# Order of work in an attention step: score pairs side by side, maxima in pairs

### Which function is being tuned?

```python
Q, K = apply_rope(Q, 0), apply_rope(K, 0)
scores = jnp.einsum('bkgtd,bksd->bkgts', Qg, K) * scale
scores = jnp.where(causal, scores, jnp.finfo(scores.dtype).min)
attn = jax.nn.softmax(scores, axis=-1)
out = jnp.einsum('bkgts,bksd->bkgtd', attn, V)
...
x = x + _L0_attn_ref(_layernorm(x, axis=-1), ...)
x = x + _L0_ffn_ref(_layernorm(x, axis=-1), ...)
```

### What was edited?

In each step the list places the two score pairs of the next step next to each other, followed by half of the step's maxima, then the values, then the other half. Before, a quarter of the maxima stood between the two score pairs, a half between the second pair and the values, and a quarter behind the values.

```diff
@@ -176,13 +176,11 @@
         take_later(start[m], ("shift", STEPS[m + 1][0]) if more and STEPS[m + 1][1] == 0 else ())
         if more:
             order.append(("score", m + 1, 0))
-        take_maxima(start[m], q, u)
-        if more:
             order.append(("score", m + 1, 1))
-        take_maxima(start[m] + q, 2 * q, u)
+        take_maxima(start[m], 2 * q, u)
         if m:
             order.append(("values", m - 1))
-        take_maxima(start[m] + 3 * q, q, u)
+        take_maxima(start[m] + 2 * q, 2 * q, u)
         if m in STEPS_TO:
             take(u - 1, start[m])
```

### What does the profiler show before the change?

How to read it: one execution, slowest core, us unless ns; L and a number is a source line. 1 busy time by engine, 2 the same in 40 slices (tenths; PEclk the granted TensorE clock), 3 DMA queues, 4 the chain that set the end, 5 groups by cost and what they waited for, 6 DMA issues and landing times.

```text
span 787.5 us, 12869 instructions
## 1 busy us (share of the span) xinstructions
PE 715.8 (91%) x4221; PEld 356.4 (45%) x4222; DVE 563.7 (72%) x1550; ACT 415.2 (53%) x638; POOL 162.5 (21%) x262
## 2 busy tenths in 40 slices
PE   5587789898999999999999998979999999999994
PEld 4365533333333333423333332433367667777772
DVE  7876879798998898898889776766225844444427
ACT  1577853464766566576566764658733322222220
POOL 4000131201010101010010101001100057777730
PEclk8777879999999999999999998999999999999996
DMA  6000000000000000000000000000086023333428
GB/s 206 1 1 1 1 3 2 1 2 1 1 2 27 2 0 1 1 1 1 28 2 1 1 2 1 2 1 0 29 328 139 1 68 101 106 100 100 104 87 282
DMA packets 15001, 34.30 MB, mean 44 GB/s; under 512 B 2475, under 2 KB 9291, under 8 KB 14731
## 3 DMA queue, kind: packets, MB, share of 16 engines
q1 hardware_dynamic: 8323, 19.19, 7.4%
q0 software_dynamic: 4512, 12.33, 5.2%
q10 hardware_dynamic: 2112, 2.10, 0.8%
HBM read 23.05 MB, written 10.35 MB: 42 GB/s over the span
## 4 chain that ended last, share of the span: by engine, by line
PE 71%; DVE 15%; ACT 5%; issue 5%; DMA 1%; POOL 1%; SPq 0%; DVEq 0%; POOLq 0%; ACTq 0%
PE ps L1377 16%; PE ps L1337 14%; PE ps L1362 11%; PE ps L1452 7%; DVE part L1047 5%; PE ps L1485 5%; PE ps L1265 3%; PE ps L1209 3%; ACT probs L749 3%; DVE unread L1051 2%; PE ps L1313 2%; PE ps L1303 2%; PE ps L1400 2%; PE ps L1228 2%; PE ps L1438 1%
## 5 line engine op out<-in xcount | busy, mean ns | idle before, releaser
L749 ACT ACTIVATE probs<-ps 128x1024 f32<-128x1024 f32 (+3 forms) x320 | 269.2, 896 | 169.2 <-PE ps L1362 168.6
L1047 DVE TENSOR_REDUCE part<-ps 128x1 f32<-128x512 f32 x384 | 254.5, 686 | 42.9 <-PE ps L1337 39.3
L1337 PE MATMUL ps<-big 96*128 96x512 bf16 (+3 forms) x640 | 208.0, 364 | 18.5 <-DVE part L1047 9.1
L1362 PE MATMUL ps<-big 99*128 99x512 bf16 (+3 forms) x640 | 167.6, 352 | 2.9 <-ACT probs L749 2.3
L1377 PE MATMUL ps<-probs,V 128*32 128x512 f32 (+3 forms) x1280 | 152.8, 550 | 7.9 <-POOL probs L585 7.9
L1337 PEld LDWEIGHTS ps<-big 96*128 96x128 bf16 x640 | 61.5, 99 | 189.2 <-DVE part L1047 89.4
L1051 DVE CUSTOM_DVE_ANT_0 unread<-ps,maskq 128x128 f32<-128x128 f32 (+3 forms) x256 | 120.4, 484 | 18.4 <-PE ps L1337 15.4
L1362 PEld LDWEIGHTS ps<-big 99*128 99x128 bf16 x640 | 57.6, 99 | 63.1 <-ACT probs L749 22.4
L568 POOL CAST M<-neg 128x16 bf16<-128x16 f32 x16 | 4.0, 252 | 348.0 <-DVE neg L1059 348.0
L585 POOL TENSOR_SCALAR_AFFINE_SELECT probs<-probs 128x512 f32<-128x512 f32 x64 | 40.3, 634 | 149.7 <-ACT probs L749 149.7
L1452 PE MATMUL ps<-big,probs 128*128 x188 | 63.4, 459 | 0.0
(11 more groups left out here) (164 smaller groups left out, 713.7 us busy)
## 6 DMA issues: line engine op xcount, KB each, us to landing
big<-wgu SPq DMA_DIRECT2D x1, 5632.0 KB
xn<-ys SPq DMA_DIRECT2D x16, 256.0 KB, 5.1
big<-wdn SPq DMA_DIRECT2D x1, 2816.0 KB
x_sb<-x SPq DMA_DIRECT2D x4, 512.0 KB, 6.1
xd<-xn ACTq DMA_DIRECT2D x4, 512.0 KB, 3.0
out<-x_sb SPq DMA_DIRECT2D x8, 256.0 KB, 3.9
big<-shift_rows SPq DMA_DIRECT2D x64, 3.0 KB
probs<-xd,tok_i POOLq DMA_INDIRECT x47, 2.8
```

The costliest lines, as they stand in the source:

```text
L749: act.activation(probs[:, m % PSLOT, 2 * h:2 * h + 2, lo:CW], ps[:, SCB + 2 * h:SCB + 2 * h + 2, lo:CW], ACT.Exp, scale=SCALE).then_inc(ex ...
L1047: dve.tensor_reduce(part[:, u % DEEP, hh, r, k:k + 1], src, AX.X, ALU.max).then_inc(ring_used, 1)
L1337: pe.matmul(bank[:, 0:w], Qs[0:KROW, GH * g + hh, t:t + P], Ks[0:KROW, g, CW * k:CW * k + w], start=True, stop=True).then_inc(ring_ready, 1)
L1362: s = pe.matmul(ps[:, SCB + 2 * h + q, lo:CW], Ks[0:SROW, g, P * j:P * j + P], Qs[0:SROW, GH * g + 2 * h + q, CW * c + lo:CW * (c + 1)], s ...
```

### How long did it take before?

| what | value |
|---|---|
| median of 3 runs | 792.98 us (792.54 to 793.29) |
| the profiled execution | 789.32 us, span 787.5 us |
| TensorE (PE) busy | 715.8 us, 91% |
| VectorE (DVE) busy | 563.7 us, 72% |
| ScalarE (ACT) busy | 415.2 us, 53% |
| chain that ended last | PE 71%, DVE 15%, ACT 5%, issue 5% |
| mean granted clock of TensorE | 0.949 |

### Did it help?

The edit cost 2.9% of the run time.

The changed kernel takes 815.13 us (median; 814.31 to 817.6) against 792.76 us: slower, by a ratio of 1.0288 (95% interval 1.0268 to 1.0308), some 22 us. The forecast was 793 us.

A forecast was written before the change was run, and what follows sets the result against it. In the attention stretch TensorE, VectorE and ScalarE share one list of steps, two of them alternating as the limit. Moving two maxima was to sum to 0 on the path, giving 793 us, range 789 to 798 us.

The forecast's parts named there:

- One maximum moves behind the score pairs and one across the values, so the sum on the path is 0: Attention steps: two maxima change place, no instruction is added or removed; effect on the path to the end 0.
- four gaps between maxima: Attention steps: gaps between issues of maxima go from 0.65, 0.22, 1.21, 0.65 to 0.22, 1.21, 0.22, 1.08 us.
- three banks cover these gaps: Between TensorE's maxima and VectorE: longest gap stays 1.21 us, two maxima on VectorE; three banks cover it before and after.
- Stalls of VectorE at one place are exchanged for as many at another: VectorE in the attention stretch: stalls only change place, sum 0; the two waits may shift a few us either way.
- a regular step with four maxima: Full attention step: TensorE needs 2.73 us, VectorE 2.42 us for four maxima before other work, ScalarE 1.94 us.
- The second score pair keeps a positive slack behind ScalarE: Second score pair: comes 0.22 us sooner, at 3.16 us; the exponentials it needs are done after 2.37 us.
- if the waits for ScalarE grow, 797.5 us: Scores behind short diagonal steps: waits grow 0.22 us each, 9 us lost at most, half likely; slower overall had chance 0.34.

### Why was the prediction wrong?

**The main cause.** The change moved work that its diff does not name. The argument of `take_maxima` is not only a share of a step, it also dates the splits (GpSimd's five small operations on a unit's finished maxima), and from that date the list places each unit's shift (the transposes on TensorE that need them). Seven shifts came one step earlier, six of them with two maxima in place of seven behind their split, and TensorE, which takes its list in order, stood still for GpSimd at six of the seven: 10.3 us in six waits of 1.55 to 2.06 us. With the seven shifts put back a step later and everything else as changed, the kernel took 804.0 us (beside 791.6 us for the kernel before) instead of 815.1, so half of the 22 us, about 11, goes with them. With the seven shifts moved early in the old order and nothing else, it took 798.9 us against 791.6. The Trainium skill says in "Trainium Architecture — The Big Picture", section "Inside one NeuronCore", that each engine has its own instruction stream and that they synchronize only through semaphores; the trace agrees in that VectorE went on with two maxima while TensorE stood 1.55 us before a shift at 409.8 us, and then itself stood 0.86 and 0.82 us for TensorE.

**One maximum moves behind the score pairs and one across the values, so the sum on the path is 0.** This is the step that failed. The forecast took the effect from the lines of the diff and not from the lists that the program writes, in which seven shifts stand one step earlier and 11 of 640 maxima one step off. It put this term at nothing; it measured 11 us. It also had one move the wrong way round: it said that a maximum comes from behind the values to ahead of them, but three stood ahead and one behind before, and two and two after, so one went from ahead to behind. Its four gaps between maxima (0.22, 1.21, 0.22 and 1.08 us) are nevertheless those of the real order. That three banks cover these gaps holds in most full steps, which lasted as long as before within 0.2 us, and TensorE's matmuls waited 8.3 us for VectorE's banks where they had waited 9.1.

**Stalls of VectorE at one place are exchanged for as many at another.** Not so. With the shifts at their old steps the changed order still costs 1.43% (804.0 us, interval 1.08 to 1.79%). VectorE's wait for maxima grew between 104 and 610 us of the profiles, from 39.3 and 14.4 us (two kinds of maximum) in the kernel before

```profile
DVE part L1047 <- PE ps L1337: 39.3, 79, 3.9
...
DVE unread L1051 <- PE ps L1337: 14.4, 27, 2.2
```

to 55.9 and 21.9 us in the changed one, with shifts early:

```profile
DVE part L1045 <- PE ps L1335: 55.9, 84, 4.1
...
DVE unread L1049 <- PE ps L1335: 21.9, 45, 3.7
```

and it was still 50.7 and 25.6 us with the shifts put back:

```profile
DVE part L1062 <- PE ps L1352: 50.7, 84, 4.1
...
DVE unread L1066 <- PE ps L1352: 25.6, 51, 3.3
```

So 53.7 us became 77.8 us, and it was 76.3 us with the shifts put back: nearly all of VectorE's added idle time comes with the order of scores, maxima and values. How much of it lies on the path to the end is not shown. The forecast argued from a regular step with four maxima. In the 64 steps that open a unit or are cut short by the diagonal the score pairs are short or the maxima many. The changed order in them alone cost 5 to 7 us (784.8 us against 779.8 us, in kernels with late shifts where GpSimd takes ready masks of diagonal blocks ahead of its splits), at nearly the same mean clock. In the 96 other steps it cost as much in the medians (785.6 us), but two executions at the same mean clock, 0.948, took 783.9 us in the old and 783.2 us in the changed order of them.

**The second score pair keeps a positive slack behind ScalarE; if the waits for ScalarE grow, 797.5 us.** They grew little: TensorE's scores waited 5.1 us for exponentials where they had waited 2.3, and the weight loads of the scores 22.2 us where they had waited 22.4. Taken directly this is 3 of the 22 us; the forecast had put this rival at 4.5 us.

**The clock, which the forecast left out.** From 87 to 700 us TensorE was granted the lower of its two levels (1.2 GHz) for 27.3 us before and for 54.6 us after. One such stretch began 1.4 us behind the shift at 409.8 us, before which TensorE had stood 1.55 us: the window from 411 to 415 us has a granted clock of 0.57, between neighbours at 1.00 (columns: stretch, us, PE, PEld, DVE, ACT and POOL busy with counts, clock, DMA share, GB/s).

```profile
400.00:411.00 11.00, 8.86 (x53) 2.62 (x52) 9.57 (x33) 5.52 (x7) 1.21 (x5) 1.00 0.00 1
411.00:415.00 4.00, 4.00 (x17) 1.02 (x16) 2.11 (x5) 1.70 (x2) 0.63 (x1) 0.57 0.01 3
415.00:420.00 5.00, 4.71 (x33) 1.46 (x32) 4.19 (x11) 2.60 (x4) 1.27 (x2) 1.00 0.00 0
```

In it the values of one step (eight matmuls of probabilities by V) took 1.93 us, against 1.06 us at full clock. Behind the other five of the six new waits, as long or longer, the clock stayed at its full level for the next 24 us and more. "TensorE: Matmul & The Clock Gate" of the Trainium skill, section "Part 1: The HAM clock gate", puts it that "the default state is throttled, and activity releases the throttle"; the trace agrees in part: the lower level came behind one of six like waits. If all of the 27.3 us more had been TensorE's limit they would have cost half, 13.7 us, as an upper bound worked out from these rows. How much of it is a cost of its own, and how much of it the shifts or the order of pairs brought, was not separated.

**What stays open.** The other half of the loss, 11 to 12 us, belongs to the changed order of scores, maxima and values, with the 11 maxima that fall into another step. Masks that stand in GpSimd's queue behind a waiting split are not its cause: with that wait taken away in both orders, 9 of the 12 us remain (788.9 against 779.8 us). In the one trace of the kernel with the shifts put back, whose span is 17.7 us over that of the kernel before, most of it arises in few places: 8.9 us in the 16 steps of units 0 to 3, 3.0 us in unit 4 and 2.9 us in unit 13, while the other units gain or lose up to 1.3 us each. Between 104 and 166 us VectorE waited 12.3 us for full maxima where it had waited 5.5 us, and between 104 and 164 us the granted clock was 0.74 where it had been 0.86. How the loss divides into scores that wait for ScalarE, VectorE without maxima and lower clock is not shown. The changed order run in parts, with the shifts kept late, costs 0.29% from unit 4 on and 0.41% in units 0 to 3, together half of what it costs in all steps.

### What carries over to other kernels?

Where a program writes the instruction order, compare the lists it writes, entry by entry for each engine, before judging an edit by its lines: an argument that looks like a label can move a short dependent chain into TensorE's way. Count what stands between a producer and the in-order engine that waits for it, with the time of the whole chain (here 1.7 us from the end of VectorE's maximum through five GpSimd operations to the transposes), not that of its busy share. And look at small engines' queues for ready work behind work that is not: GpSimd was busy for 21% of the span, yet one or two masks put ahead of each of four splits made the kernel before faster by 1.6%.

### What did the runs show of the hardware that was not expected?

The same stall of TensorE was followed by the lower clock in one execution and not in another, of two kernels with the same list for TensorE. In the kernel before TensorE waited 2.05 us for VectorE to free a bank, up to 195.84 us, and the clock stayed at its full level:

```profile
195.84 0.39 PE L1337 MATMUL ps<-big 96*128 96x512 bf16 x1 [2.05 <-DVE part L1047]
196.16 1.06 PE L1377 MATMUL ps<-probs,V 128*32 128x512 f32 x8
```

In the old order with masks ahead of splits on GpSimd the same wait ended at 195.45 us, the lower level ran from 195.6 to 199.0 us, and the same values took 1.94 us:

```profile
195.45 0.53 PE L1349 MATMUL ps<-big 96*128 96x512 bf16 x1 [2.05 <-DVE part L1059]
195.91 1.94 PE L1389 MATMUL ps<-probs,V 128*32 128x512 f32 x8
```

So the length of a stall alone did not decide whether the lower level came. In the kernel before it did come behind one of 2.10 us, which ended at 147.10 us: the lower level ran from 147.5 to 150.9 us.

```profile
147.10 1.59 PE L1377 MATMUL ps<-probs,V 128*32 128x512 f32 x8 [2.10 <-POOL probs L585]
```

The run-to-run spread of one kernel follows the mean granted clock. The old order with masks ahead of splits took 783.93, 782.28, 777.12 and 777.37 us at 0.948, 0.951, 0.961 and 0.961, with the same instructions.
